# Routing moved into attention's block, weight splits beside the first rows, first expert's low parts shared with GpSimd

### What does this kernel compute?

```python
# B, T, D = 4, 2048, 512; 16 heads of 32; 8 experts, top 2; all float32
xn = layernorm(x)
q, k, v = split(xn @ W_qkv.T); q, k = rope(q), rope(k)
s = softmax(causal(q @ k.T / sqrt(32))) @ v @ W_out.T
logits = xn.reshape(-1, 512) @ router_w + router_b
w, e = top_k(logits, 2); w = softmax(w)          # per token: two experts, two weights
rows = xn sorted by expert                        # ragged groups, 16384 rows
y = (silu(rows @ we_gate[e]) * (rows @ we_up[e])) @ we_down[e]
out = x + s * silu(sum over the two choices of w * y)
```

### What does the change do?

Three things change. The routing has no block of its own: its programs become the first part of the last block, its constants are fetched in the projection (with attention's masks), and only GpSimd and SyncE wait for its end where they use it. The small first block is gone: the first rows are fetched ahead of the weights, and the splits of the weights alternate with the parts of the first rows. And of the first expert's 12 low parts VectorE makes 4 and GpSimd 8. SyncE raises the semaphores of the last block ahead of the first loads of attention, and issues these before it lets attention start.

```diff
-        project(nc, scope, x, wqkvT, rwT, rb, cos, sin, ident, ident_sb, logits, qk_d, v_d, xn_d)
+        project(nc, scope, x, wqkvT, rwT, rb, cos, sin, ident, ident_sb, kept, logits, qk_d, v_d, xn_d)
...
-                route(nc, scope, cst, logits, pos, wts, padpos, blk_e, operands)
+                route(nc, scope, keep, stages, cst_sb, logits, pos, wts, padpos, blk_e, operands)
...
+            rows_w = wqkvT.rearrange("(k p) o -> p k o", p=P)
+            sp.dma_start(xin[0][:, :, :], rows(x, 0)).then_inc(x_in[0], 16)
+            sp.dma_start(ident_sb[:, :], ident).then_inc(ident_in, 16)
+            for k in range(KD):
+                sp.dma_start(wraw[:, k, :], rows_w[:, k, :]).then_inc(w_in[k], 16)
+            sp.dma_start(rwraw[:, :, :], rwT.rearrange("(k p) e -> p k e", p=P)).then_inc(loaded, 16)
...
             sp.dma_start(xin[1][:, :, :], rows(x, 1)).then_inc(x_in[1], 16)
+            for dst, src in kept:
+                sp.dma_start(dst[:, :], src).then_inc(kept_in, 16)
...
             statistics(0, 0, 0)
             normalise(0, 0, 0, first=True)
             for k in range(KD):
+                dve.wait_ge(high, k + 1 + UP)
+                nc.vector.tensor_tensor(w[1][:, k, 0:OC], wraw[:, k, :], w[0][:, k, 0:OC].bitcast(f32),
+                                        ALU.subtract).then_inc(low, 1)
                 low_part(0, 0, k)
+            dve.wait_ge(loaded, 4 * 16 + UP)
...
             deviation(0, 0)
+            weights_high(0)
             store_rows(0, 0)
             for k in range(KD):
                 high_part(0, 0, k)
+                if k < KD - 1:
+                    weights_high(k + 1)
...
+            pe.wait_ge(ident_in, 16 + UP)
             for k in range(KD):
                 turn(0, 0, k)
+            pe.wait_ge(low, KD + 1 + UP)
...
-            dve.wait_ge(got, 16)
...
+        stages.routed = routed
+        stages.add(sync, gpsimd, vector, scalar, tensor)
...
     def first_loads(self, sp):
         for s in self.sems:
             sp.sem_inc(s, UP)
+        self.load_q(sp, 0, 0)
         self.load_kv(sp, 0, 0)
-        for c in range(CPB):
+        for c in range(1, CPB):
             self.load_q(sp, 0, c)
-        for dst, src in self.constants:
-            sp.dma_start(dst[:, :], src).then_inc(self.cst_in, 16)
...
         def gpsimd(pool):
             pool.wait_ge(started, 1)
+            stages.routed(pool)
...
-            pe.wait_ge(o.cst_in, 3 * 16 + UP)
+            pe.wait_ge(o.filled, 3 + UP)
...
     def gpsimd(pool):
+        stages.attention_products_over(pool)
+        for q in range(KD, 2 * KD):
+            low_part(pool, 0, 0, q)
+
+        pool.wait_ge(w_lo, 2 * KD + UP)
+        for q in range(2 * KD, PARTS):
+            low_part(pool, 0, 0, q)
...
-        for q in range(PARTS):
+        for q in range(KD):
             low_part(dve, 0, 0, q)
-            if q == 3:
-                rows_low(dve, 0, 0)
+        rows_low(dve, 0, 0)
```

More of the change, by code:

```diff
@@ L89, in build @@
         padpos = sb("padpos", [P, 2 * E], i32)
+        cst_sb = sb("route_consts", [P, C_ALL], f32)
+        mask_sb, maskT_sb, idb_sb = (sb(name, [P, P], bf16) for name in ("mask", "maskT", "identity_bf16"))
+        kept = ((cst_sb, cst), (mask_sb, cmask), (maskT_sb, cmaskT), (idb_sb, identb))
         blk_e = sb("blk_e", [1, NBLK], i32)
-        project(nc, scope, x, wqkvT, rwT, rb, cos, sin, ident, ident_sb, logits, qk_d, v_d, xn_d)
+        project(nc, scope, x, wqkvT, rwT, rb, cos, sin, ident, ident_sb, kept, logits, qk_d, v_d, xn_d)
         with ExitStack() as keep:
@@ L95, in build @@
             with ExitStack() as ctx:
-                operands = AttentionOperands(nc, scope, ctx, keep, qk_d, v_d, cmask, cmaskT, identb)
-                route(nc, scope, cst, logits, pos, wts, padpos, blk_e, operands)
+                operands = AttentionOperands(nc, scope, ctx, keep, qk_d, v_d, mask_sb, maskT_sb, idb_sb)
+                route(nc, scope, keep, stages, cst_sb, logits, pos, wts, padpos, blk_e, operands)
                 attend(nc, scope, keep, stages, operands, xn_d, attn_d, xs_d, pos, padpos)
@@ L103, in build, with _ @@
             block = keep.enter_context(nc.Block())
+            @block.vector
+            def _(dve):
+                for program in stages.vector:
+                    program(dve)
             @block.sync
@@ L115, in _ @@
                     program(pool)
[L117 to L120, removed]
             @block.scalar
@@ L146, in add, with project @@
         self.tensor.append(tensor)
-def project(nc, scope, x, wqkvT, rwT, rb, cos, sin, ident, ident_sb, logits, qk_d, v_d, xn_d):
+def project(nc, scope, x, wqkvT, rwT, rb, cos, sin, ident, ident_sb, kept, logits, qk_d, v_d, xn_d):
     f32, f32r = mybir.dt.float32, mybir.dt.float32r
@@ L166, in rows @@
             return array[bass.ds((c % NCH) * CH, CH), :].rearrange("(t p) d -> p t d", p=P)
[L168 to L209, removed]
         xn = [sb(f"xn{n}", [P, TPC, D], f32) for n in range(2)]
@@ L217, in project @@
         xT = [[sb(f"xT{n}_part{m}", [P, KD, CH], f32r) for m in range(2)] for n in range(2)]
+        v_sb = sb("v_sb", [P, TPC, D + E], f32)
+        with ExitStack() as c2:
+            sb2 = scope(c2, "split")[0]
+            wraw = sb2("wraw", [P, KD, OC], f32)
+            rwraw = sb2("rwraw", [P, KD, E], f32)
         prod = sb("rope_products", [P, 2, 2, 2, CH], f32)
@@ L220, in project @@
         rot_p = [sb(f"rotated_part{m}", [P, 2, 2, CH], f32r) for m in range(2)]
-        v_sb = sb("v_sb", [P, TPC, D + E], f32)
+        loaded, w_in = sem("small_loaded"), [sem(f"weights_in{k}") for k in range(KD)]
+        ident_in, rw_high, high, low = sem("ident_in"), sem("router_high"), sem("weights_high"), sem("weights_low")
         tp = [ps(f"transposed{n}") for n in range(2)]
@@ L227, in project @@
         bn, agg, stdd, rs, normed = sem("bn"), sem("agg"), sem("stdd"), sem("rs"), sem("normed")
-        eps_set = sem("eps_set")
+        eps_set, kept_in = sem("eps_set"), sem("kept_in")
         passed = sem("passed")
@@ L257, in _ @@
                 sp.sem_inc(s, UP)
+            rows_w = wqkvT.rearrange("(k p) o -> p k o", p=P)
[4 more added lines that the diff above has]
+            sp.dma_start(rwraw[:, :, :], rwT.rearrange("(k p) e -> p k e", p=P)).then_inc(loaded, 16)
+            sp.dma_start(rb_sb[:, :], rb).then_inc(loaded, 16)
+            sp.dma_start(cos_sb[:, :], cos).then_inc(loaded, 16)
+            sp.dma_start(sin_sb[:, :], sin).then_inc(loaded, 16)
             sp.dma_start(xin[1][:, :, :], rows(x, 1)).then_inc(x_in[1], 16)
+            for dst, src in kept:
+                sp.dma_start(dst[:, :], src).then_inc(kept_in, 16)
             with sp.Fori(0, B) as b:
@@ L279, in _ @@
                                 sp.dma_start(dst, rot_p[part][:, m, h, :].bitcast(f32)).then_inc(qk_out[m], 16)
+            sp.wait_ge(kept_in, 4 * 16 + UP)
             for n in range(2):
@@ L328, in _ @@
             for k in range(KD):
+                dve.wait_ge(high, k + 1 + UP)
+                nc.vector.tensor_tensor(w[1][:, k, 0:OC], wraw[:, k, :], w[0][:, k, 0:OC].bitcast(f32),
+                                        ALU.subtract).then_inc(low, 1)
                 low_part(0, 0, k)
+            dve.wait_ge(loaded, 4 * 16 + UP)
+            nc.vector.tensor_copy(rw[0], rwraw[:, :, :]).then_inc(rw_high, 1)
+            dve.wait_ge(rw_high, 1 + UP)
+            nc.vector.tensor_tensor(rw[1], rwraw[:, :, :], rw[0].bitcast(f32), ALU.subtract).then_inc(low, 1)
             statistics(1, 0, 1)
@@ L394, in rotated, with weights_high @@
                 nc.scalar.activation(rot_p[0][:, r % 2, h, :], rot[:, h, :], ACT.Copy).then_inc(r_hi, 1)
+            def weights_high(k):
+                act.wait_ge(w_in[k], 16 + UP)
+                nc.scalar.activation(w[0][:, k, 0:OC], wraw[:, k, :], ACT.Copy).then_inc(high, 1)
             act.wait_ge(eps_set, 1 + UP)
             deviation(0, 0)
+            weights_high(0)
             store_rows(0, 0)
@@ L499, in constants, with route @@
     return c
-def route(nc, scope, cst, logits, pos, wts, padpos, blk_e, attention):
+def route(nc, scope, keep, stages, cs, logits, pos, wts, padpos, blk_e, attention):
     f32 = mybir.dt.float32
@@ L508, in route @@
     with ExitStack() as ctx:
-        sb, ps, sem = scope(ctx, "route")
-        cs = sb("consts", [P, C_ALL], f32)
+        sb, ps, sem = scope(ctx, "route", keep=keep)
         t3 = sb("tmp3", [P, NT, E], f32)
@@ L535, in route @@
         be = sb("block_expert", [1, NBLK], f32)
[L536 to L540, removed]
+        cnt = [ps(f"bank{n}") for n in range(8)][-1]
+        step, counted, expd = sem("dve_step"), sem("counted"), sem("exp_done")
         less, ones = cs[:, C_LESS:C_ONE], cs[:, C_ONE:C_THR]
@@ L544, in per_expert, with sync, gpsimd, vector @@
             return ap.rearrange("p (e o) -> p e o", o=1).to_broadcast([P, E, n])
-        @block.sync
-        def _(sp):
```

(39 more changed lines are left out.)

### What did one profiled run look like?

How to read it: one execution, slowest core, us unless ns; L and a number is a source line. 1 busy time by engine, 2 the same in 40 slices (tenths; PEclk the granted TensorE clock), 3 DMA queues, 4 the chain that set the end, 5 groups by cost and what they waited for, 6 DMA issues and landing times. The chain is left out here.

```text
span 4341.3 us, 95909 instructions
## 1 busy us (share of the span) xinstructions
PE 4206.0 (97%) x27232; PEld 2907.0 (67%) x27232; DVE 2927.5 (67%) x5395; ACT 2342.0 (54%) x4777; POOL 2412.6 (56%) x2516
## 2 busy tenths in 40 slices
PE   7999968999999999999999999989999999999998
PEld 6888854555555455554555555459999999999876
DVE  5555557777777777776777767637677676676466
ACT  2222212555555555655555555557777777777411
POOL 2444443888888888888888888841111111111276
PEclk9999986999999999999999999989999999999999
DMA  5666674224343243431443314248788787788798
GB/s 196 204 209 204 201 203 96 75 64 106 94 106 82 57 106 97 102 87 52 106 103 97 91 52 101 75 132 245 243 249 248 243 246 249 248 245 243 252 357 312
DMA packets 410106, 703.16 MB, mean 162 GB/s; under 512 B 49888, under 2 KB 155744, under 8 KB 397280
## 3 DMA queue, kind: packets, MB, share of 16 engines
q1 hardware_dynamic: 343136, 522.68, 42.4%
q0 software_dynamic: 26880, 88.10, 6.1%
q10 hardware_dynamic: 39808, 88.62, 5.8%
HBM read 487.85 MB, written 210.37 MB: 161 GB/s over the span
## 5 line engine op out<-in xcount | busy, mean ns | idle before, releaser
L1035 DVE TENSOR_REDUCE attend_piece_max<-attend_s_psum 128x1 f32<-128x512 f32 (+3 forms) x2560 | 1432.3, 603 | 536.4 <-PE attend_s_psum L1121 521.8
L1093 ACT ACTIVATE attend_probsT<-attend_t_psum 128x512 f32<-128x512 f32 (+3 forms) x2560 | 1236.2, 536 | 962.4 <-PE attend_t_psum L1144 927.8
L984 POOL TENSOR_TENSOR attend_prob_sums<-attend_probsT 128x512 f32<-128x512 f32 (+1 forms) x1024 | 1211.3, 1210 | 388.8 <-ACT attend_probsT L1093 388.0
L1121 PE MATMUL attend_s_psum<-attend_operands_k_rows,attend_operands_q_rows 96*128 96x512 f32 (+3 forms) x2560 | 1037.8, 409 | 1.2 <-DVE attend_piece_max L1035 1.2
L1144 PE MATMUL attend_t_psum<-attend_operands_q_rows,attend_operands_k_rows 98*128 98x512 f32 (+3 forms) x2560 | 1012.1, 406 | 3.4 <-ACT attend_probsT L1093 3.3
L1337 POOL TENSOR_TENSOR experts_hidden_part<-experts_hidden,experts_hidden_part 128x256 fp32r<-128x256 f32 x284 | 218.7, 770 | 1009.7 <-ACT experts_hidden_part L1397 1009.7
L1305 DVE TENSOR_TENSOR experts_weights_part<-experts_raw,experts_weights_part 128x512 fp32r<-128x512 f32 x852 | 582.4, 722 | 131.1 <-ACT experts_weights_part L1300 124.4
L1144 PEld LDWEIGHTS attend_t_psum<-attend_operands_q_rows,attend_operands_k_rows 98*128 98x128 f32 x2560 | 497.4, 195 | 177.1 <-ACT attend_probsT L1093 105.0
L1154 PE MATMUL attend_o_psum<-attend_probsT,attend_operands_v_blocks 128*32 128x512 f32 (+3 forms) x5120 | 600.6, 541 | 1.0 <-ACT attend_o_sum L1099 0.9
L1121 PEld LDWEIGHTS attend_s_psum<-attend_operands_k_rows,attend_operands_q_rows 96*128 96x128 f32 x2560 | 508.4, 199 | 127.2 <-DVE attend_piece_max L1035 71.4
L1300 ACT ACTIVATE experts_weights_part<-experts_raw 128x512 fp32r<-128x512 f32 x852 | 492.2, 618 | 10.1 <-DMA experts_raw<-in_wg 10.1
(11 more groups left out here) (134 smaller groups left out, 4204.0 us busy)
## 6 DMA issues: line engine op xcount, KB each, us to landing
experts_raw<-in_wg SPq DMA_DIRECT2D x71, 1024.0 KB, 5.1
experts_raw<-in_wu SPq DMA_DIRECT2D x71, 1024.0 KB, 5.1
experts_raw<-in_wd SPq DMA_DIRECT2D x71, 1024.0 KB, 7.6
attend_operands_k_rows<-kT_parts SPq DMA_DIRECT2D x48, 1024.0 KB, 14.0
attend_operands_q_rows<-qT_parts SPq DMA_DIRECT2D x192, 256.0 KB, 5.1
experts_x_rows<-sorted_rows SPq DMA_DIRECT2D x284, 128.0 KB, 7.3
expert_rows<-experts_y_rows ACTq DMA_DIRECT2D x71, 512.0 KB, 6.4
qT_parts<-project_rotated_part SPq DMA_DIRECT2D x128, 256.0 KB
```

Of the source, the lines that this page charges most:

```text
L984: nc.gpsimd.tensor_tensor(dst, first, pt[:, b % PR, 0:w], ALU.add).then_inc(added, 1)
L1035: nc.vector.tensor_reduce(mx[:, s, h, t, piece:piece + 1], s_ps[i % SU][:, 0:w], AX, ALU.max).then_inc(s_used, 1)
L1093: nc.scalar.activation(pt[:, i % PR, 0:w], t_ps[i % TR][:, 0:w], ACT.Exp, scale=SCALE)\
L1121: last = nc.tensor.matmul(dst[:, 0:w], qt[c][0:KQ, h, t * P:(t + 1) * P], kt[par][0:KQ, h, piece * CH:piece * CH + w], start=piece < c, st ...
```

### How fast was the old version?

| | |
|---|---|
| timed, median of 3 | 4336.06 us |
| profiled execution, its own time | 4343.1 us |
| span of the profile | 4341.3 us |
| TensorE (PE) busy | 4206.0 us, 97% |
| VectorE (DVE) busy | 2927.5 us, 67% |
| ScalarE (ACT) busy | 2342.0 us, 54% |
| GpSimd (POOL) busy | 2412.6 us, 56% |
| granted TensorE clock, mean | 0.983 |
| GpSimd addition of 128x512 (L984), mean of one | 1210 ns |
| VectorE low part of a weight piece of 128x512 (L1305), mean of one | 722 ns |

### What did the forecast say?

The prediction took the time as a chain of stages, each paced by one engine, where a seam counts only if the next stage starts sooner: 4336 - 7 (start) - 11 (routing) - 0 (first expert) = 4318 us, between 4311 and 4327.

### Faster or slower?

The edit hardly moved the run time (-0.22%).

The changed kernel takes 4329.56 us, the median of 10 runs (4325.14 to 4337.15), beside 4336.7 us for 10 runs of the kernel before (4331.45 to 4344.42). The medians lie 7.1 us apart. The ratio over all runs is 0.9978, 95% interval 0.997 to 0.9986; of 4336.7 us that is 9.5 us gained, between 6.1 and 13.0 us. The forecast was 18 us.

What follows compares the result with a forecast made beforehand.

Steps and rivals of the forecast that it cites:

- The start, forecast 7 us sooner: Start of the projection: rows fetched first bring the first product from 32.65 to near 25.5 us, and this reaches the end.
- 5 us of the weights' splits inside the chain: Start: of the 7.31 us that VectorE's four weight splits take, 5 us were put on the path to the first product.
- the estimated 7.5: Start: the time in us at which the first rows of x, fetched ahead of the weights, were estimated to land.
- The routing, forecast 11 us: Seam from routing to attention: an earlier chain start and a vanishing gap, or SyncE's bound, each save near 11 us.
- in 29.8 us, at about 655: VectorE's routing chain: starting about 3.5 us sooner, at 625, it keeps its 29.8 us length and ends at about 655 us.
- that delay for SyncE's loads (some 3 us): Last block: SyncE raises its semaphores first, some 3 us, then issues the first loads before letting the engines into attention.
- The other bound that was forecast: Entry to attention: SyncE raises semaphores and issues the first loads before it lets the engines in, at about 653 us.
- The gap of 8.08 us ahead of attention, "nearly goes": Between the routing chain's end (658.38 us) and attention's first maximum (666.46): a block's end and new start, nearly removed.
- The first expert, 0: First expert's weights: GpSimd's low parts end about 0.8 us late, absorbed by TensorE's later 7.89 us wait; counted 0.
- the 1.21 counted: First expert: the us GpSimd was taken to need for one 128x512 operation, from the page, in making low parts.
- one for the second expert's weights: First expert: TensorE's later wait of 7.89 us, read as for the second expert's weights, absorbs GpSimd's lateness.

### Why was the prediction wrong?

The main cause: the routing gave about half of what was forecast, because the chain of small VectorE operations met GpSimd's fills earlier in their run and stood still behind them for 8.7 us instead of 3.5. Forecast were 7 us from the start, 11 from the routing and 0 from the first expert, 4318 us in all with a range of 4311 to 4327. The kernel took 4329.56 us, a ratio of 0.9978 (0.997 to 0.9986), some 9.5 us gained instead of 18. Of the 8.5 us that are missing, the traces put 5.3 into the routing's chain and 1.0 into the start; the other 2 or so are not traced to one stage, but the gap ahead of attention, counted as 8.08 us, was 5.35 us in a second trace of the kernel before.

- **The start, forecast 7 us sooner: right, a little large.** The first rows were to be fetched ahead of the weights, with 5 us of the weights' splits inside the chain. The first product moved from 32.65 to 26.61 us, 6.0 us. The first rows were used at 8.92 us, not at the estimated 7.5; from there to the first product it took 17.7 us, against 17.9 forecast. With the old start put back the ratio to the kernel before was 0.9994 (0.9985 to 1.0002) instead of 0.9978 and 0.998, a difference of 6.1 to 6.9 us of 4340, uncertain by about 5. And the projection lasted 591.4 to 595.9 us behind the new start and 592.2 to 596.1 behind the old one, so no trace shows the gain lost there. This agrees with the forecast that the start reaches the end whole; it does not prove it.
- **The routing, forecast 11 us: the step that failed is "in 29.8 us, at about 655".** It took the length of VectorE's routing chain before as a fixed sum of work and moved its start only. The start did move: behind the last logits VectorE idled 11.57 us instead of 14.95, 3.4 us less, where 3.5 were forecast. The length did not hold, for it already contained waiting: in the kernel before the chain runs beside two fills of GpSimd, 6.92 us each, at 625.78 and 632.76 us, and one small operation over 64 columns takes 1.25 us (to 632.75) and 2.60 us (to 639.73), each to the end of a fill, where it needs 0.19. The lines of the kernel before:

```profile
625.78 13.89 POOL L830 MEMSET attend_operands_k_rows<- 2x8192 f32 x2 [0.77 <-SPq L817]
...
631.50 1.25 DVE L578 TENSOR_SCALAR route_first_index<-route_first_index 128x64 f32<-128x64 f32 x1
...
637.13 2.60 DVE L578 TENSOR_SCALAR route_first_index<-route_first_index 128x64 f32<-128x64 f32 x1
...
658.20 0.19 DVE L640 CAST kept_blk_e<-route_block_expert 1x72 int32<-1x72 f32 x1
```

In the changed kernel the routing starts 4.0 us ahead of the fills instead of 2.8 us behind them, since GpSimd waits 3.93 us instead of 0.77 for SyncE, which now raises the semaphores of the whole last block first. The prediction counted that delay for SyncE's loads (some 3 us) and not for the fills. Two such operations now begin 3.45 and 1.38 us into a fill, instead of 5.72 and 4.37, and take 3.52 and 5.59 us. The waiting grew from 3.5 to 8.7 us and the chain from 29.8 to 35.1 us. Without waiting it is 26.3 us in both, 29.76 - 3.47 and 35.06 - 8.73.

- **What shows it.** With the fills moved behind the routing, and TensorE's wait for them to the first product that reads them, both operations took 0.19 us, the first maximum came 30.4 instead of 35.1 us after the routing's start, and the kernel took 4326.89 us against 4332.18 us on the same chip. With the same fills cut into 16 pieces they took 0.55 and 0.62 us and the kernel 4328.6 us. By the ratio, 0.9967 (0.9955 to 0.9979), some 14 of the 18 us are gained with the fills moved. The other bound that was forecast, that SyncE issues its first loads before it lets attention start (about 653 us), binds, with the new start, only in these two kernels.
- **The Trainium skill states this lock.** "SBUF — State Buffer", section "Who interferes with whom", says that VectorE in its two-port mode, which copies, casts and operations with a scalar (TENSOR_SCALAR) can take, contends with GpSimd for a port pair, and that whoever comes second "fully blocks". The traces agree: waits of 3.52 and 5.59 us to the end of the running fill, and none among the reductions and the operations on two tensors (0.69 us each over 512 columns) in the same stretch. Which mode an operation ran in is not read from a trace.
- **The gap of 8.08 us ahead of attention, "nearly goes": it went.** But its size came from one trace; a second trace of the kernel before has 5.35 us. Over two traces of each kernel the routing saves 3.7 to 6.4 us, not 11.
- **The first expert, 0: right in the sum, wrong in a size.** GpSimd makes eight of the twelve low parts of the first expert's weights, and its first four were to end 0.8 us behind the old start of the products. The first products start later by 2.1 us. Six of the eight parts took 1.26 to 1.28 us each, near the 1.21 counted; the second and third took 1.71, and two operations of VectorE in the same stretch took 1.75 us each instead of 0.68. So the two engines held each other up, which the sum left out. The loss was absorbed: from attention's last sums to the product behind TensorE's next wait it took 28.5 to 29.5 us in five traces with the sharing and 28.8 to 29.1 us in three without. That next wait was read as one for the second expert's weights. Its line names VectorE; VectorE stood behind ScalarE, which waited 10.06 us for gate weights to land, so the reading holds two steps further back.
- **What stays open.** At the first maximum the pairs of traces show 10.2 to 12.3 us, the timed ratios 8.7 and 9.5 us. The difference lies within the ratios' intervals (6.1 to 13.0 us for the first). No stage behind showed a steady loss: attention, the experts and the projection each differ by 1.7 to 4.7 us among eight traces, without a clear side, and the combination took 229.6 to 242.2 us, following the gathers' wait. Whether a part of the gain is given back there was not settled.

### What carries over to other kernels?

The length of a chain in one profile is work plus what ran beside it: before moving a chain, look for the same operation with two durations in it, and ask what the other engine was doing where it was long. Small VectorE copies and operations of one tensor with a scalar should not share a stretch with long GpSimd fills; move the fills, or cut them, and the wait is bounded by one piece. Work handed to GpSimd is not free for VectorE either: the two slowed each other where both read two tensors. A seam's gap or a gather's tail read from a single profile carries its spread into the forecast, so a range of a few tenths of a per cent needs a second profile of the kernel before.

### What was not expected of the hardware?

A VectorE operation that waits for GpSimd shows no idle time: the wait stands in its own duration, 5.59 us for 128x64 that takes 0.19, and counts as busy. Its end follows the fill's by 0.05 us: 630.49 us for a fill that ran from 623.52 for 6.92 us. Which operations wait depends on what GpSimd does: VectorE's operations on two tensors kept their 0.69 us beside fills, which only write, and took 1.75 us instead of 0.68 beside GpSimd's operations on two tensors. And a kernel that nothing alters spreads over 4331.97 to 4348.33 us in 22 runs on one chip; in eight traces the combination, which all of these kernels share, took 229.6 to 242.2 us, and its gathered rows kept VectorE waiting 78.1 to 88.2 us.
